# Self attention by head over four batches instead of by batch over four heads, on one core

**Trace summary.** One profiled execution on the slowest core, in us unless ns is written; L12 is line 12 of the kernel. 1 busy time (PEld: TensorE's weight loads), 2 busy tenths in 40 slices (PEclk: granted clock), 3 DMA queues, 4 the chain that ended last, 5 costly groups with the idle time before them and its releaser, 6 DMA issues. The chain is left out here.

```text
span 1935.6 us, 33933 instructions
## 1 busy us (share of the span) xinstructions
PE 1565.1 (81%) x10768; PEld 1310.1 (68%) x10768; DVE 1297.5 (67%) x3401; ACT 884.0 (46%) x2232; POOL 515.1 (27%) x454
## 2 busy tenths in 40 slices
PE   5799999999997289999679999997721378888881
PEld 4688888888886145555369999995511267777770
DVE  5566666666666677777376666664689667666664
ACT  4454555555454167776643333334444253333331
POOL 2223223232321121110020000001254106766661
PEclk8899999999999599999889999997965558999995
DMA  5200000000000532321000000001000138999995
GB/s 190 83 0 0 0 0 0 0 0 0 0 0 1 176 103 75 75 76 52 1 1 1 0 0 0 0 1 44 1 0 0 65 112 269 285 292 296 273 283 148
DMA packets 61041, 140.43 MB, mean 73 GB/s; under 512 B 6816, under 2 KB 43952, under 8 KB 58768
## 3 DMA queue, kind: packets, MB, share of 16 engines
q1 hardware_dynamic: 45344, 117.69, 18.7%
q0 software_dynamic: 15168, 21.37, 5.4%
q10 hardware_dynamic: 432, 0.20, 0.0%
HBM read 112.73 MB, written 25.97 MB: 72 GB/s over the span
## 5 line engine op out<-in xcount | busy, mean ns | idle before, releaser
L288 POOL TENSOR_TENSOR A_qk<-A_t 128x512 f32<-128x512 f32 x128 | 168.0, 1312 | 424.6 <-DVE A_t L463 424.6
L841 DVE TENSOR_REDUCE B_negmax<-bank 128x2 f32<-128x512 f32 x256 | 164.7, 687 | 54.1 <-PE bank L763 51.1
L174 PE MATMUL bank<-A_wqkv_hi,A_xT_hi 128*128 128x512 f32 x384 | 170.2, 443 | 17.9 <-DVE A_wqkv_lo L473 17.9
L690 ACT ACTIVATE B_pr<-bank 128x512 f32<-128x512 f32 x256 | 147.7, 602 | 64.0 <-PE bank L754 61.9
L1875 PE MATMUL bank<-F_xT,F_w 128*128 128x128 f32 x1264 | 158.4, 279 | 2.6 <-DMA F_w<-in_m_wb 2.3
L997 ACT ACTIVATE all_ctx<-bank 128x176 f32<-128x176 f32 (+2 forms) x176 | 58.0, 330 | 214.2 <-PE bank L176 207.1
L176 PE MATMUL bank<-A_wqkv_hi,A_xT_lo 128*128 128x512 f32 x384 | 154.1, 401 | 0.0
L1875 PEld LDWEIGHTS bank<-F_xT,F_w 128*128 128x128 f32 x1264 | 150.8, 196 | 4.8 <-DMA F_w<-in_m_wb 4.0
L175 PE MATMUL bank<-A_wqkv_lo,A_xT_hi 128*128 128x512 f32 x384 | 153.1, 399 | 0.0
L1712 POOL DMA_INDIRECT acc<-all_ctx,F_index x79 | 126.1, 1596 | 73.3 <-ACT all_ctx L1786 36.5
L174 PE MATMUL bank<-C_up_hi,C_xT_hi 128*128 128x352 f32 (+2 forms) x352 | 123.6, 351 | 13.3 <-POOL C_down_lo L968 10.3
(11 more groups left out here) (326 smaller groups left out, 4269.0 us busy)
## 6 DMA issues: line engine op xcount, KB each, us to landing
F_w<-in_m_wb SPq DMA_DIRECT2D x79, 770.0 KB, 6.1
all_ctx<-in_wqkv SPq DMA_DIRECT2D x8, 768.0 KB, 4.2
spread<-B_part SPq DMA_DIRECT2D x16, 384.0 KB, 2.8
BC_up<-in_f_up SPq DMA_DIRECT2D x1, 4224.0 KB, 13.6
all_ctx<-in_ctx SPq DMA_DIRECT2D x2, 2048.0 KB, 7.6
B_KS<-spread SPq DMA_DIRECT2D x16, 192.0 KB
B_QS<-spread SPq DMA_DIRECT2D x16, 192.0 KB
BC_down<-in_f_down SPq DMA_DIRECT2D x1, 2176.0 KB, 18.3
```

The lines of the kernel that those rows point to most:

```text
L174: nc.tensor.matmul(out, s_hi, m_hi, start=start, stop=False)
L288: nc.gpsimd.tensor_tensor(qk[:, i], t1[:, i], t2[:, i], ALU.add).then_inc(rotated[i], 1)
L690: nc.scalar.activation(pr[h % (2 * HB)][:], s_ps[h % 2][:], ACT.Exp).then_inc(p_ready, 1)
L841: nc.vector.tensor_reduce(negmax[:, :, g], m_ps[g % 2][:], AX.X, ALU.max, negate=True).then_inc(max_ready, 1)
```

**Timings so far.**

- time, median of 3 runs: 1943.53 us (1936.39 to 1943.61)
- profiled execution, its own time: 1937.36 us
- its span in the profile: 1935.6 us
- TensorE busy: 1565.1 us, 81%
- VectorE busy: 1297.5 us, 67%
- ScalarE busy: 884.0 us, 46%
- GpSimd busy: 515.1 us, 27%
- self attention: first matmul of the stage, last casts: about 9 us, about 616 us
- TensorE busy in 200 to 600 us: 398.9 us

**Task.**

```python
def _L0_attn_ref(x, w_qkv, w_o):
    N_HEADS, HEAD_DIM, WINDOW = 16, 128, 64
...
    qkv = jnp.einsum('bnd,ed->bne', x, w_qkv)
    q, k, v = jnp.split(qkv, 3, axis=-1)
...
    q, k = _rope(q, k, offset=0)      # t * cos + rotate_half(t) * sin
    valid = (j > i - WINDOW) & (j <= i)
    scores = jnp.einsum('bhnd,bhkd->bhnk', q, k) * scale
    scores = jnp.where(valid[None, None], scores, -jnp.inf)
    att = jax.nn.softmax(scores, axis=-1)
    out = jnp.einsum('bhnk,bhkd->bhnd', att, v)
...
    return jnp.einsum('bni,di->bnd', out, w_o)
...
x = _layernorm(x + _L0_attn_ref(x, L0_attn_w_qkv, L0_attn_w_o), axis=-1)
```

**Change tried.** A unit is now one head of four batches, again 64 units, written out without a loop. The stationary operand of the query and key projections is now the weight, and the moving one is the transposed `x` of four batches, so their result stands with the head's features in the partitions, as the scores need it. The turn of halves becomes a copy across partitions by ScalarE (two of 64x512 for queries and two for keys), VectorE multiplies by cos, GpSimd by sin and adds. Values are still projected with tokens in the partitions, one batch and four heads per unit, one unit ahead. The probabilities are transposed behind the key projection. The output projection adds one head into two banks of four batches, which a product with zero opens once in 16 units. Weights come in 32 pieces of 256 KB through four slots, three split ahead of the first unit and two in each unit after that, and each product waits for its own piece. The second half of `ctx` is loaded when the last unit no longer uses its space. The row norm's moments are taken for four batches at once.

Cut to its core, with most removed lines and the declarations of semaphores left out:

```diff
+    def aggregate(self, b):
+        self.nc.vector.bn_aggr(self.stats[:, b], self.all_moments[:, b]).then_inc(self.stats_ready, 1)
...
+    BG = 4
+    NBG, U = B // BG, B // BG * H
+    TW = BG * P
+    RV = 7
+    SLOTS, PIECE = 4, 2 * KC * HD
+    wqk_hi, wqk_lo = (room.sb(f"wqk_{n}", [P, H, KC, 2, HD], F32R) for n in ("hi", "lo"))
+    wv_hi, wv_lo = (room.sb(f"wv_{n}", [P, G, KC, GW], F32R) for n in ("hi", "lo"))
     wo_hi, wo_lo = (room.sb(f"wo_{n}", [P, H, D], F32R) for n in ("hi", "lo"))
+    ctx = room.early["ctx"]
+    HALF = B * D // 2
+    staged = [ctx[:, n * PIECE:(n + 1) * PIECE] for n in range(SLOTS)]
+    moved = [ctx[:, HALF + i * TW:HALF + (i + 1) * TW] for i in range(2)]
+    s = ctx[:, HALF + 2 * TW:HALF + 3 * TW].rearrange("p (b t) -> p b t", b=BG)
+    pT = ctx[:, HALF + 3 * TW:HALF + 4 * TW].rearrange("p (b t) -> p b t", b=BG)
+    cos = room.sb("cos", [P, P])
+    sin = room.sb("sin", [P, P])
     mask = room.sb("mask", [P, P])
+    xT_hi, xT_lo = ([room.sb(f"xT_{n}{j}", [P, KC, TW], F32R) for j in range(2)] for n in ("hi", "lo"))
+    qT = [[room.sb(f"{n}T{j}", [P, BG, P]) for j in range(2)] for n in "qk"]
+    v = [room.sb(f"v{j}", [P, GW]) for j in range(RV)]
+    negmax = room.sb("negmax", [P, BG])
+    total = room.sb("total", [P, BG])
+    inverse = room.sb("inverse", [P, BG])
+    oT_hi, oT_lo = (room.sb(f"oT_{n}", [P, BG, P], F32R) for n in ("hi", "lo"))
+    zero = room.sb("zero", [P, P], F32R)
...
+    WQK = [("qk", h) for h in range(H)]
+    PIECES = WQK[0:1] + [("v", 0), ("v", 1)]
+    for u in range(1, H):
+        PIECES.append(WQK[u])
+        if u % 4 == 3 and u + 1 < H:
+            PIECES += [("v", (u + 1) // 2), ("v", (u + 1) // 2 + 1)]
+        if u % 2 == 1 and u >= 3:
+            PIECES.append(("wo", (u - 3) // 2))
+    PIECES.append(("wo", H // 2 - 1))
+    NPIECE = len(PIECES)
+    LEAD = 3
+    def piece(n, qk, wv, wo):
+        kind, at = PIECES[n]
+        if kind == "qk":
+            return qk[:, at].rearrange("p c i e -> p (c i e)")
+        if kind == "v":
+            return wv[:, at // KC, at % KC]
+        return wo[:, 2 * at:2 * at + 2].rearrange("p h d -> p (h d)")
+    def ready_at(kind, at):
+        return PIECES.index((kind, at)) + 1
+    def split_in(u):
+        return range(min(NPIECE, LEAD + 2 * u), min(NPIECE, LEAD + 2 * u + 2))
+    def live(u):
+        return 0 <= u < U
+    def turns_x(u):
+        return live(u) and u % H in (H - 4, H - 3) and u // H + 1 < NBG
+    STEPS = range(U + 4)
...
         @block.sync
         def _(sp):
+            sp.dma_start(X[:, 0:BG * D].rearrange("p (b d) -> p b d", b=BG), A["x"][:, 0:BG, :]).then_inc(x_loaded, 16)
             sp.dma_start(ident[:], A["ident"]).then_inc(ident_loaded, 16)
+            for n in range(NPIECE):
+                if n == 2 * SLOTS:
+                    sp.dma_start(X[:, BG * D:B * D].rearrange("p (b d) -> p b d", b=B - BG),
+                                 A["x"][:, BG:B, :]).then_inc(rest_loaded, 16)
                 reached(sp, w_split, n - SLOTS + 1)
+                sp.dma_start(staged[n % SLOTS], piece(n, A["wqk"], A["wv"], A["wo"])).then_inc(w_loaded[n % SLOTS], 16)
+            sp.wait_ge(w_split, NPIECE)
+            load(sp, A, [n for n in EARLY if n != "ctx"], room.early, early_loaded)
+            sp.dma_start(ctx[:, 0:HALF], A["ctx"][:, 0:HALF]).then_inc(early_loaded, 16)
+            sp.wait_ge(o_made, U)
+            sp.wait_ge(pT_made, U)
+            sp.wait_ge(rotated[1], U)
+            sp.dma_start(ctx[:, HALF:2 * HALF], A["ctx"][:, HALF:2 * HALF]).then_inc(early_loaded, 16)
+            sp.wait_ge(early_loaded, 16 * (len(EARLY) + 1))
...
         @block.gpsimd
         def _(pool):
+            pool.wait_ge(table_loaded, 48)
+            for u in range(U):
                 for i in range(2):
+                    to = moved[i].rearrange("p (b t) -> p b t", b=BG)
+                    pool.wait_ge(shifted[i], u + 1)
+                    nc.gpsimd.tensor_tensor(to, to, sin[:, None, :].to_broadcast([P, BG, P]), ALU.mult).then_inc(turned[i], 1)
+                    pool.wait_ge(turned[i], u + 1)
+                    nc.gpsimd.tensor_tensor(qT[i][u % 2][:], qT[i][u % 2][:], to, ALU.add).then_inc(rotated[i], 1)
...
+            def split_weights(n):
+                act.wait_ge(w_loaded[n % SLOTS], 16 * (n // SLOTS + 1))
+                nc.scalar.copy(piece(n, wqk_hi, wv_hi, wo_hi), staged[n % SLOTS]).then_inc(w_hi, 1)
+            def copy_xT(g, c, src):
+                act.wait_ge(xT_made, g * KC + c + 1)
+                if g >= 2:
+                    act.wait_ge(v_made, (g - 1) * H)
+                    act.wait_ge(made[1], (g - 1) * H)
+                nc.scalar.copy(xT_hi[g % 2][:, c], src[:]).then_inc(xT_copied, 1)
+            def copy_v(m):
+                act.wait_ge(v_made, m + 1)
+                reached(act, o_made, (m - RV) // 4 * 4 + 4)
+                nc.scalar.copy(v[m % RV][:], v_ps[:]).then_inc(v_taken, 1)
+            def shift(i, u):
+                act.wait_ge(scaled[i], u + 1)
+                reached(act, rotated[i], u)
+                nc.scalar.copy(moved[i][0:HD // 2], qk_ps[i][HD // 2:HD])
+                nc.scalar.copy(moved[i][HD // 2:HD], qk_ps[i][0:HD // 2]).then_inc(shifted[i], 1)
+            copy_xT(0, 0, v_ps)
+            copy_xT(0, 1, qk_ps[1])
+            for n in range(LEAD):
+                split_weights(n)
+            copy_v(0)
+            for u in STEPS:
+                if live(u - 3):
+                    act.wait_ge(o_made, u - 2)
+                    reached(act, wo_done, u - 3)
+                    nc.scalar.copy(oT_hi[:], o_ps[:]).then_inc(oT_copied, 1)
+                if turns_x(u - 1):
+                    copy_xT((u - 1) // H + 1, (u - 1) % H - (H - 4), v_ps)
+                if live(u):
+                    shift(0, u)
+                if live(u - 2):
                     act.wait_ge(pT_made, u - 1)
                     reached(act, o_made, u - 2)
+                    nc.scalar.copy(pT, pT_ps[:]).then_inc(pT_copied, 1)
+                if live(u):
+                    shift(1, u)
+                if live(u + 1):
+                    copy_v(u + 1)
+                if live(u - 1):
                     act.wait_ge(max_ready, u)
+                    for b in range(BG):
+                        e = nc.scalar.activation(s[:, b], s[:, b], ACT.Exp, bias=negmax[:, b:b + 1],
+                                                 accum_out=total[:, b:b + 1])
                     e.then_inc(e_ready, 1)
+                for n in split_in(u):
+                    split_weights(n)
             norm.scalar_part(act)
...
-            def turn(i, b, g):
-
-                u = b * G + g
-                pe.wait_ge(rotated[i], u)
-                if i == 0:
-                    reached(pe, copied[1], u - 1)
-                    if g == 0 and has_next(b - 1 if isinstance(b, int) else b):
-                        pe.wait_ge(xT_split, b + 1)
-                else:
-                    pe.wait_ge(copied[0], u)
-                for h in range(HG):
-                    m = nc.tensor.transpose(turn_ps[:, h * HD:(h + 1) * HD],
-                                            qk[:, i, h * HD:(h + 1) * HD], ident[:])
-                m.then_inc(turned[i], 1)
...
+            def turn_x(g, c, to):
+                if g == 1 and c == 0:
+                    pe.wait_ge(rest_loaded, 16)
+                if g:
+                    pe.wait_ge(v_taken, g * H - 3 + c + 1)
+                for b in range(BG):
+                    at = (g * BG + b) * D + c * P
+                    m = nc.tensor.transpose(to[:, b * P:(b + 1) * P], X[:, at:at + P], ident[:])
+                m.then_inc(xT_made, 1)
+            def project(i, u):
+                g, h = u // H, u % H
+                reached(pe, shifted[i], u)
                 for c in range(KC):
+                    m = split_product(nc, qk_ps[i][:], (wqk_hi[:, h, c, i], wqk_lo[:, h, c, i]),
+                                      (xT_hi[g % 2][:, c], xT_lo[g % 2][:, c]), c == 0, c == KC - 1)
                 m.then_inc(made[i], 1)
+            def project_v(m):
+                g, j, b = m // H, m % H // 4, m % 4
+                reached(pe, v_taken, m)
+                pe.wait_ge(xT_split, KC * g + KC)
+                if g == 0 and b == 0:
+                    pe.wait_ge(w_split, ready_at("v", 2 * j + 1))
+                if turns_x(m - 2):
+                    pe.wait_ge(xT_split, KC * (g + 1) + (m - 2) % H - (H - 4) + 1)
                 for c in range(KC):
+                    k = split_product(nc, v_ps[:], (xT_hi[g % 2][:, c, b * P:(b + 1) * P], xT_lo[g % 2][:, c, b * P:(b + 1) * P]),
+                                      (wv_hi[:, j, c], wv_lo[:, j, c]), c == 0, c == KC - 1)
+                k.then_inc(v_made, 1)
+            def project_heads(u):
+                g, h = u // H, u % H
+                pe.wait_ge(oT_split, u + 1)
+                if h == 0:
+                    reached(pe, added, g * BG)
```

(245 more changed lines are left out.)

79 lines of the change are left out of this document (removed).

**Outcome.** Run time went down by 1.6%.

The changed kernel takes 1909.55 us (median of 4 runs, 1906.47 to 1912.05) against 1943.06 us before (also 4 runs): the ratio is 0.9835, with a 95% interval of 0.9808 to 0.9861. It is faster by 33.5 us; 61 were forecast, and the time lies above the stated range of 1866 to 1906.

What follows compares the result with a forecast made beforehand. The prediction took TensorE to bound the steady units; start, 15 early units and 49 steady ones (13 + 15 x 9.1 + 49 x 7.95) gave 539 us against about 602, stated as about 61 us less: 1882 us, between 1866 and 1906.

Steps and rivals of the forecast that it cites:

- TensorE bounds the old unit, and the transposes that fall away are worth 0.9 us, which leaves 7.95 us: Steady units: TensorE takes 8.9 us each; dropping two groups of four query and key transposes saves 0.9, leaving 7.95 us.
- The other engines stay under TensorE's pace: Steady units: ScalarE rises to about 5.7 us, GpSimd to 5.1, VectorE loses work; all should stay under 7.95 us.
- A loop of ScalarE, VectorE and GpSimd at 9.5 us a unit: All units: shift, sin product, add, softmax form a loop; no stage gain, about 1960 us; slower given 0.04, same 0.02.
- The sum of the prediction itself: Up to the last projections: 13 + 15 x 9.1 + 49 x 7.95 = 539 us, against about 602 us before.
- The first 15 units at 9.1 us: First 15 units: two weight pieces stand in ScalarE's and VectorE's chain of softmax, casts and shifts; estimated 9.1 us each.
- The start, with unit 0 at about 13 us: Start: TensorE no longer waits for the wo pieces, so unit 0 can start at about 13 us.
- The drain and the norm keep their length: After the last projections: the drain and the norm take as long as before, so the gain there is nothing.

**Why the prediction was right in its direction and wrong in its size.**

**The main cause.** The changed kernel gained 33.5 us where 61 were forecast. The change took two groups of transposes, 0.88 us a unit, from TensorE, which bound the old unit of 8.88 us. It also doubled GpSimd's work and put its 1.29 us addition of the keys beside VectorE's product of probabilities and inverse sums. Both inputs of that product lie in SBUF, and it takes 1.68 us there instead of 0.69. VectorE and ScalarE work in a closed loop over the units (normalize the probabilities, multiply by cos, shift halves, exponentials), which takes 7.31 us without this hold-up and 8.31 with it, more than TensorE's 7.82. So about half of what TensorE could have saved is lost. With the exponentials in PSUM, so that the product has one SBUF input, the kernel took 1882.4 us, against 1938.3 for the kernel before in the same session; with GpSimd's addition cut to 4 of 512 columns it took 1879.0 us.

**TensorE bounds the old unit, and the transposes that fall away are worth 0.9 us, which leaves 7.95 us: right.** With eight transposes put back into the changed kernel its late units took 8.70 us, and with the hold-up of the product taken away instead they took 7.82. The predicted 7.95 was 0.13 too long for a usual unit; with the transposes of `x` at every sixteenth unit and its neighbours the mean over units 16 to 63 was 7.91 us in both kernels without the hold-up.

**The other engines stay under TensorE's pace: this is the step that failed.** The argument compared busy sums, about 5.7 us on ScalarE and 5.1 on GpSimd, with a unit of 7.95. The sums were fair: 66.45 us of ScalarE and 60.53 of GpSimd in 100 us of 12 units are 5.5 and 5.0 us. But a busy sum is not the pace of engines that wait for each other in turn: the loop takes 7.31 us even without the hold-up, only 0.5 under TensorE's pace. And the product's duration was taken from a kernel in which it never met GpSimd. A loop of ScalarE, VectorE and GpSimd at 9.5 us a unit was named as the strongest way to a kernel no faster, with slower GpSimd products as an example of its cause. GpSimd's products did not slow (1.29 us with sin, 1.28 before for the addition); VectorE's did. The price is 47 x (8.36 - 7.95) = 19 us. With the 11 us by which unit 16 came late (below) that is 30 us. The sum of the prediction itself ran from 602 to 539 us, 63 less and not 61, so these two terms account for the about 30 us by which the gain fell short of it.

**A row that warned of it was there.** In the kernel before, VectorE's plain copy of a finished row of `x` takes 1142 ns in median and 293 at best in this stage, and 294 in median in the cross attention. The trace has one at 415.24, inside GpSimd's 1.27 us addition that began at 414.96:

```profile
414.96 1.27 POOL L288 TENSOR_TENSOR A_qk<-A_t 128x512 f32<-128x512 f32 x1 [0.75 <-DVE A_t L463]
...
415.24 1.14 DVE L121 TENSOR_SCALAR all_X<-A_row 128x256 f32 x1
```

It ends at 416.38, 0.15 us behind GpSimd. An operation that takes four times its shortest duration, beside GpSimd, is a hold-up to be priced wherever GpSimd will newly stand beside VectorE. The row does not tell which operations are held up. This copy has one SBUF input, and yet the maximum over the scores, with one SBUF input too, takes its usual 0.69 us right behind the start of one of GpSimd's additions (here in the kernel with the exponentials in PSUM):

```profile
401.13 1.30 POOL L299 TENSOR_TENSOR A_qT<-A_qT,all_ctx 128x512 f32<-128x512 f32 x1
401.19 0.69 DVE L498 TENSOR_REDUCE A_negmax<-all_ctx 128x4 f32<-128x512 f32 x1
```

The Trainium skill, SBUF — State Buffer, section "Who interferes with whom", says that a VectorE instruction with two SBUF inputs contends with a GpSimd instruction that reads SBUF, and that one with at most one SBUF input outside its two-port modes does not. The traces agree: 1.70 us with two inputs, 0.69 with one of them moved to PSUM, and 0.69 for the maximum. No run here shows whether the copy ran in such a mode.

**The first 15 units at 9.1 us: too low by 0.6 us for the usual unit, and the hold-up is in it too.** The chain of casts and splits was rightly seen, since with the short addition the usual early unit took 9.02 to 9.06 us. In the changed kernel it took 9.7, and it still did with the product alone freed (exponentials in PSUM). The splits of the weights have two SBUF inputs too. One pair took 1.95 us with GpSimd's addition at 49.12 us beside it, where the pair at 9.34 us, with GpSimd idle, took 1.29:

```profile
49.12 1.26 POOL L299 TENSOR_TENSOR A_kT<-A_kT,all_ctx 128x512 f32<-128x512 f32 x1
49.59 1.95 DVE L459 TENSOR_TENSOR A_wqk_lo<-all_ctx,A_wqk_hi 128x512 fp32r<-128x512 f32 x2 [3.80 <-ACT A_wqk_hi L309]
```

So the splits are the likely cause; the short addition frees them, but is also shorter itself. Units 12 and 13, where the next four batches of `x` are also transposed, took 11.5 and 10.3 us, which the prediction left out, and units 8 and 11 took 10.8 us each for a reason that no run shows. Unit 16 was due at about 161 us by the sum (13 + 15 x 9.1 + 7.95, and 3.3 from the start of a unit to its cos product) and came at 171.85; with the short addition it came at 161.15. That it hit the sum so closely is partly luck: units 8, 12 and 13 took 9.6 to 11.1 us there, and unit 0 only 7.8.

**The start, with unit 0 at about 13 us: right.** TensorE's wait for the last weights is gone, the first query projection is at 13.5 us, and the changed kernel is 9.3 us ahead at unit 16. No run separates the waits per piece from the order by heads in that part.

**The drain and the norm keep their length: right.** From the queries' cos product of the last unit to the computation of the norm's offsets it was 24.1 us after and 23.7 us before.

The 61 us were thus about the gain of a kernel without the hold-up: the one with the short addition, which leaves part of the keys' sum out, gained 59.2 us. What that kernel saves by the missing addition alone is not separated, but the one with the exponentials in PSUM leaves nothing out and gained 55.9.

**What to carry to other kernels.**

Before work is moved to GpSimd, list VectorE's operations with two SBUF inputs that will run at the same time, and price each at its own time plus what is left of GpSimd's (0.69 + 1.15 = 1.84 us here, somewhat above the 1.70 measured). A small second input counts too: here it was the 128x4 inverse sums. Where such operations lie in a loop between engines, move one input to PSUM or the GpSimd work to another phase. Compare the new unit with the closed loops between engines, and not with their busy sums alone. And look in the old trace for one operation whose median is far above its minimum: it can show a hold-up before it costs anything.

**What the runs showed of the hardware.**

- GpSimd's product with a broadcast operand, in place, takes 1.29 us for 128x512 fp32, as its addition does (1.28 us).
- ScalarE copies 64x512 fp32 from one half of PSUM's partitions to the other half in SBUF in 0.58 us, about the same as a 128x512 copy from PSUM (0.59 us).
- ScalarE's exponentials of 128x128 fp32 written to PSUM start every 0.39 us, as those written to SBUF do.
- The hold-up goes both ways: when a pair of VectorE's splits, with two SBUF inputs, started 0.2 us ahead, GpSimd's product at 20.96 us took 1.74 us instead of 1.27:

```profile
20.75 2.51 DVE L459 TENSOR_TENSOR A_wqk_lo<-all_ctx,A_wqk_hi 128x512 fp32r<-128x512 f32 x2 [2.37 <-ACT A_wqk_hi L309]
...
20.96 1.74 POOL L297 TENSOR_TENSOR all_ctx<-all_ctx,A_sin 128x512 f32<-128x512 f32 x1
```
